# Centering a layer norm with a product on TensorE, and a new order of the work around it

**Trace summary.** The page is one execution under the profiler, slowest core; times in us unless marked ns, Lnnn a source line. Parts: engine busy times, 40 slices in busy tenths (PEclk is TensorE's granted clock), DMA queues, the critical chain, the costliest instruction groups (busy, mean ns, idle before and its releaser), DMA issues.

```text
span 692.3 us, 7685 instructions
## 1 busy us (share of the span) xinstructions
PE 504.4 (73%) x1968; PEld 325.5 (47%) x1969; DVE 444.9 (64%) x1015; ACT 330.0 (48%) x676; POOL 351.1 (51%) x281
## 2 busy tenths in 40 slices
PE   6999997671555447567979985676897887878780
PEld 4766665330233212123356753454564755646660
DVE  0679999977999999998167773666443343343110
ACT  2778888763334314354389984440422222232130
POOL 4324444302665437765133321223588878878875
PEclk9999999875555557998889997557999999999896
DMA  6424442547211124443000004552133333333333
GB/s 205 131 56 125 130 123 65 195 118 205 124 52 69 54 98 149 178 158 129 2 0 1 0 1 195 158 137 73 31 43 48 40 43 45 43 44 44 41 38 27
DMA packets 46305, 59.17 MB, mean 85 GB/s; under 512 B 10774, under 2 KB 39116, under 8 KB 45500
## 3 DMA queue, kind: packets, MB, share of 16 engines
q1 hardware_dynamic: 32016, 39.86, 18.4%
q0 software_dynamic: 12976, 17.99, 13.7%
q10 hardware_dynamic: 1276, 0.89, 0.5%
HBM read 38.25 MB, written 20.47 MB: 85 GB/s over the span
## 4 chain that ended last, share of the span: by engine, by line
POOL 26%; issue 23%; DVE 20%; PE 16%; DMA 6%; ACT 6%; DVEq 1%; ACTq 1%; PEldq 0%; PEld 0%; POOLq 0%; SPq 0%
POOL out L1796 12%; POOL work L1786 7%; DVE work L1096 4%; DVE xs L605 3%; POOL work L1230 2%; DMA x_rows<-work 2%; PE psum L355 2%; PE psum L529 2%; POOL work L1249 2%; PE psum L1835 2%; DVE psum L1072 1%; PE psum L250 1%; POOL work L1237 1%; DVE work L440 1%; ACT psum L946 1%
## 5 line engine op out<-in xcount | busy, mean ns | idle before, releaser
L1796 POOL DMA_INDIRECT out<-xs,work x64 | 100.8, 1575 | 27.8 <-issue 18.6
L1873 ACT ACTIVATE xs<-psum,vec 128x512 f32<-128x512 f32 x64 | 44.0, 687 | 103.5 <-PE psum L1825 101.9
L1773 DVE TENSOR_SCALAR_CACHE_REDUCE work<-psum,first 128x272 f32<-128x272 f32 x64 | 32.0, 500 | 86.9 <-PE psum L1766 86.9
L634 POOL TENSOR_SCALAR xs<-work,convw_s,vec 128x272 f32<-128x272 f32 x32 | 46.1, 1447 | 67.4 <-ACT work L561 67.4
L1786 POOL DMA_INDIRECT work<-x_rows,work x64 | 62.1, 970 | 30.9 <-issue 17.7
L1835 PEld LDWEIGHTS psum<-dt,xs 128*128 128x128 f32 x512 | 68.9, 211 | 3.3 <-issue 0.5
L1835 PE MATMUL psum<-dt,xs 128*128 128x128 f32 x512 | 68.8, 293 | 0.1
L878 PE MATMUL psum<-work,ident 128*128 128x272 f32 x64 | 34.9, 700 | 42.4 <-POOL work L1244 42.4
L952 ACT ACTIVATE psum<-first,vec 128x544 f32<-128x544 f32 (+1 forms) x28 | 24.9, 888 | 82.9 <-DVE first L1082 82.9
L1825 PE MATMUL psum<-work,dt 128*128 128x512 f32 x128 | 59.8, 593 | 0.8 <-DVE work L1776 0.8
L1766 PE MATMUL psum<-first,work 128*128 128x273 f32 x128 | 42.3, 426 | 10.9 <-DVE work L1756 9.7
(11 more groups left out here) (256 smaller groups left out, 1163.4 us busy)
## 6 DMA issues: line engine op xcount, KB each, us to landing
first<-patches_in SPq DMA_DIRECT2D x16, 432.0 KB, 3.6
dt<-w_in SPq DMA_DIRECT2D x2, 2048.0 KB, 11.0
dt_tab<-dt SPq DMA_DIRECT2D x16, 255.0 KB, 3.4
dt_tab<-dtx SPq DMA_DIRECT2D x16, 255.0 KB, 4.2
work<-bc_tab SPq DMA_DIRECT2D x8, 510.0 KB, 6.6
h_save<-work SPq DMA_DIRECT2D x1, 2176.0 KB, 8.2
work<-bc_head SPq DMA_DIRECT2D x2, 1088.0 KB, 12.1
work<-h_save SPq DMA_DIRECT2D x1, 2176.0 KB, 9.1
```

Of the source, the lines that this page charges most:

```text
L634: nc.gpsimd.tensor_scalar(both(xs, b)[:, h, :], xpad[s][:, h, 0:T], convw_s[:, h * KC:h * KC + 1], vec[:, V_CB + h:V_CB + h + 1], ALU.mult ...
L1796: pool.indirect_dma_start(out, bass.IndirectOffsetOnAxis(ap=idx[:, i:i + 1], axis=0), oute[u % 2][:, j, :], None, compute_op=ALU.add).then ...
L1873: nc.scalar.activation(hid[u % 2][:, f, :], bank[f][:, 0:UNIT], ACT.Gelu, bias=vec[:, V_B1 + u // 2 * FT + f:V_B1 + u // 2 * FT + f + 1]). ...
```

**Old kernel.**

| what | value |
|---|---|
| time, median of 3 runs | 688.55 us (687.09 to 688.89) |
| the profiled execution's own time | 694.07 us |
| span of the profiled execution | 692.3 us |
| PE (TensorE matmul) busy | 504.4 us, 73% |
| DVE (VectorE) busy | 444.9 us, 64% |
| ACT (ScalarE) busy | 330.0 us, 48% |
| POOL (GpSimd) busy | 351.1 us, 51% |
| L274 DVE, the subtraction of the mean, in the first stage | 16 of 432 ns, 6.9 us |
| L280 DVE, the scale, in the first stage | 16 of 431 ns, 6.9 us |
| L244 PE, the mean's product, in the first stage | 32 instructions, 11.7 us |
| last DVE instruction of the first stage (L469) | 161.18 us, lasts 0.72 us |

**Computes.**

```python
def _layernorm(x, axis=-1, eps=1e-05):
    m = jnp.mean(x, axis=axis, keepdims=True)
    v = jnp.var(x, axis=axis, keepdims=True)
    return (x - m) / jnp.sqrt(v + eps)

proj = jnp.einsum('bnp,dp->bnd', patches, W) + b
h = jnp.concatenate([jnp.concatenate([cls, proj], axis=1) + pos_emb, txt], axis=1)

xz = _layernorm(h) @ in_w.T + in_b
x_, z = (xz[..., :DI], xz[..., DI:])
xc = jax.lax.conv_general_dilated(x_.transpose(0, 2, 1), conv_w, window_strides=(1,), padding=[(K - 1, 0)],
                                  feature_group_count=DI, dimension_numbers=('NCH', 'OIH', 'NCH'))
x_ = (xc + conv_b[None, :, None]).transpose(0, 2, 1)
x_ = x_ * jax.nn.sigmoid(x_)
bcd = x_ @ xp_w.T + xp_b
B_s = bcd[..., :DS]
C_s = bcd[..., DS:2 * DS]
dt = jax.nn.softplus(bcd[..., 2 * DS:] @ dt_w.T + dt_b)
...  # the scan over tokens, output product, second norm, experts
```

**Patch.** The norm of the first stage gets its own class. TensorE multiplies the image by identity minus the mean matrix, so that bank 5 holds the centred values themselves; ACT squares them from that bank and DVE scales them from that bank into SBUF. DVE's subtraction is gone. The bank is held until the scale is done, where it was free after the subtraction. The identity moves from the late to the early loads, since DVE builds the matrix from it once.

All engines get a new order. The patch product now has lag 2 where it had lag 0, the norm has lag 2 throughout, where its products, squares, logarithm and exponential had lag 1 and its scale lag 3; the other lags stand. On DVE the step `series` is cut in two, with the convolution between the polynomial and the predicated copy, and the scale moves behind `total`. On PE `rows` comes ahead of the norm and `steps` last.

```diff
@@ -279,6 +279,27 @@
                 dve.wait_ge(self.rstd, b + 1)
                 dve.tensor_tensor(row(self.dst, b), row(self.dst, b), self.rsb[s], ALU.mult).then_inc(self.out, 1)
 
+        class CentredNorm(Norm):
+
+            def pe_mean(self, b, s):
+                pe = nc.tensor
+                if isinstance(b, int) and b == 0:
+                    pe.wait_ge(centre_ok, 1)
+                pe.wait_ge(self.src_ok, b + 1)
+                freed(pe, self.out, b, 1)
+                pe.matmul(bank[5][:, 0:T], centre, row(self.src, b), start=True, stop=True).then_inc(self.mean, 1)
+
+            def act_square(self, b, s):
+                act = nc.scalar
+                act.wait_ge(self.mean, b + 1)
+                freed(act, self.var, b, 2)
+                act.activation(self.sqb[s], bank[5][:, 0:T], ACT.Square).then_inc(self.sq, 1)
+
+            def dve_scale(self, b, s):
+                dve = nc.vector
+                dve.wait_ge(self.rstd, b + 1)
+                dve.tensor_tensor(row(self.dst, b), bank[5][:, 0:T], self.rsb[s], ALU.mult).then_inc(self.out, 1)
+
 
 
 
@@ -295,10 +316,12 @@
         tokr_s = m.take(P, rows=3)
         tokc_s = m.take(TI, rows=3)
         xpad = m.two(NH, T + KC - 1)
-        norm_in = Norm("norm_in", hT, xn, tok_ev, m)
+        centre = m.take(P)
+        centre_ok = sem("centre_ok")
+        norm_in = CentredNorm("norm_in", hT, xn, tok_ev, m, tok_ev)
         EARLY = [(tokw_s, tokw), (tokr_s, tok_rows), (tokc_s, tok_cols), (meanm[:, :], mean_c), (vec[:, :], vecs),
-                 (convw_s[:, :], convw)]
-        LATE = [(ident[:, :], ident_c), (xpw_s[:, :, :], xpw), (xprow_s[:, :, :], xprow), (xpb_s[:, :], xpb),
+                 (convw_s[:, :], convw), (ident[:, :], ident_c)]
+        LATE = [(xpw_s[:, :, :], xpw), (xprow_s[:, :, :], xprow), (xpb_s[:, :], xpb),
                 (dtw_s[:, :, :], dtw), (negA[:, :, :], alog), (outw_s[:, :, :], outw), (wr_s[:, :], wr),
                 (lane[:, :], place_c[:, 0:2]), (group[:, :], group_c), (below[:, :], below_c),
                 (steps[:, :, :], steps_c), (lowx[:, :], iota_c)]
@@ -326,6 +349,7 @@
                         mm = nc.tensor.matmul(bank[(4, 7)[a]][:, 0:NH * P], xprow_s[:, k, a * P:(a + 1) * P],
                                               dtw_s[:, k, :], start=(k == 0), stop=(k == NH - 1))
                     mm.then_inc(w_mm, 1)
+                pe.wait_ge(bcf_ev, 1)
                 for h in range(NH):
                     for k in range(NH):
                         mm = nc.tensor.matmul(bank[1][:, h:h + 1], dtw_s[:, k, h * P:(h + 1) * P],
@@ -338,6 +362,7 @@
                 pe.wait_ge(fold_ok, 1)
 
             def rows(b, s):
+                pe.wait_ge(x_ok, b + 1)
                 freed(pe, bcf_ev, b, 1)
                 apart(pe)
                 for k in range(NH):
@@ -367,7 +392,6 @@
                     act.wait_ge(w_mm, a + 1)
                     nc.scalar.copy(wdt[:, a, :], bank[(4, 7)[a]][:, 0:NH * P]).then_inc(w_ev, 1)
                 act.wait_ge(bias_ok, 2)
-                act.wait_ge(xph_ok, 3)
 
 
             def sp_a(b, s):
@@ -392,6 +416,8 @@
             def rows(b, s):
 
                 act.wait_ge(xp_mm, b + 1)
+                if isinstance(b, int) and b == 0:
+                    act.wait_ge(xph_ok, 3)
                 if not (isinstance(b, int) and b < 2):
                     act.wait_ge(head_kept[s], b * 8 - s * 8)
                     act.wait_ge(bc_kept[s], b * 16 - s * 16)
@@ -408,7 +434,7 @@
             return setup, sp_a, sp_e, sp_l, sp_q, rows
 
         def steps_dve(dve):
-            def setup(b, s):
+            def prepare(b, s):
                 if not (isinstance(b, int) and b == 0):
                     return
                 nc.vector.memset(xhalf[:, :], 1.0).then_inc(xph_ok, 1)
@@ -418,6 +444,10 @@
                 nc.vector.memset(series_at[:, :], -0.75 * THIRD_ROOT).then_inc(bias_ok, 1)
                 dve.wait_ge(late_in, 16 * len(LATE))
                 nc.vector.tensor_tensor(xph[:, :], xpb_s[:, :], xhalf[:, :], ALU.mult).then_inc(xph_ok, 1)
+
+            def setup(b, s):
+                if not (isinstance(b, int) and b == 0):
+                    return
                 dve.wait_ge(w_mm, NH + 1)
                 nc.vector.tensor_tensor(dt_bias[:, :], bank[1][:, 0:NH], vec[:, V_DTB:V_DTB + NH],
                                         ALU.add).then_inc(bias_ok, 1)
@@ -451,6 +481,8 @@
                 dve.wait_ge(dt_ser, b + 1)
                 nc.vector.scalar_tensor_tensor(dser[s], dser[s], 0.8125, both(dt, b), ALU.add, ALU.mult).then_inc(
                     ser_ok, 1)
+
+            def pick_series(b, s):
                 dve.wait_ge(ser_ok, b + 1)
                 dve.wait_ge(dt_mask, b + 1)
                 dve.wait_ge(dt_log, b + 1)
@@ -468,7 +500,7 @@
                 apart(dve)
                 nc.vector.tensor_tensor(both(dtx, b), both(dt, b), both(xs, b), ALU.mult).then_inc(dtx_ok, 1)
 
-            return setup, relu, small, series, total, times_x
+            return prepare, setup, relu, small, series, pick_series, total, times_x
 
         def head_rows(eng, lo, hi):
 
@@ -540,7 +572,7 @@
                                           inw_s[:, h * P:(h + 1) * P], row(xn, b), start=True, stop=True)
                 mm.then_inc(in_mm, 1)
             steps, rows = steps_pe(pe)
-            pipelined(pe, (norm_in.pe_mean, 1), (tok, 0), (inproj, 3), (norm_in.pe_var, 1), (steps, 6), (rows, 6))
+            pipelined(pe, (tok, 2), (rows, 6), (norm_in.pe_mean, 2), (inproj, 3), (norm_in.pe_var, 2), (steps, 6))
 
         def start_act(act):
             for dst, src in EARLY:
@@ -579,8 +611,9 @@
                 nc.scalar.activation(both(dtx, b), both(dtx, b), ACT.Exp, scale=-1.0).then_inc(c_sig, 1)
             setup, sp_a, sp_e, sp_l, sp_q, rows = steps_act(act)
             act.wait_ge(pads_ok, 2)
-            pipelined(act, (c_e, 5), (norm_in.act_square, 1), (c_l, 5), (evict, 0), (c_s, 5), (pad, 3),
-                      (norm_in.act_log, 1), (norm_in.act_exp, 1), (setup, 6), (sp_a, 6), (rows, 6), (sp_e, 6), (sp_l, 6), (sp_q, 6))
+            pipelined(act, (evict, 2), (c_e, 5), (c_l, 5), (norm_in.act_square, 2), (c_s, 5), (pad, 3),
+                      (norm_in.act_log, 2), (rows, 6), (norm_in.act_exp, 2), (setup, 6), (sp_a, 6), (sp_e, 6), (sp_q, 6),
+                      (sp_l, 6))
             act.wait_ge(h_saved, 16)
             head_rows(act, EARLY_ROWS, B)
 
@@ -590,6 +623,7 @@
             dve.wait_ge(consts_in, 16 * len(EARLY))
             nc.vector.tensor_scalar(nvec[:, :], vec[:, V_INB:V_INB + 2 * NH], -1.0, None, ALU.mult).then_inc(nvec_ok, 1)
             dve.wait_ge(pads_ok, 2)
+            nc.vector.tensor_tensor(centre, ident[:, :], meanm[:, :], ALU.subtract).then_inc(centre_ok, 1)
 
             def conv(b, s):
 
@@ -609,9 +643,9 @@
                 dve.wait_ge(c_sig, b + 1)
                 apart(dve)
                 nc.vector.tensor_tensor(both(xs, b), both(xs, b), both(dtx, b), ALU.mult).then_inc(x_ok, 1)
-            setup, relu, small, series, total, times_x = steps_dve(dve)
-            pipelined(dve, (relu, 7), (norm_in.dve_scale, 3), (small, 7), (norm_in.dve_center, 1),
-                      (series, 7), (conv, 4), (total, 7), (silu, 5), (times_x, 7), (setup, 6))
+            prepare, setup, relu, small, series, pick_series, total, times_x = steps_dve(dve)
+            pipelined(dve, (relu, 7), (small, 7), (series, 7), (conv, 4), (pick_series, 7), (silu, 5), (total, 7),
+                      (norm_in.dve_scale, 2), (times_x, 7), (setup, 6), (prepare, 5))
 
         def start_pool(pool):
             pool.wait_ge(batch_in[1], 32)
```

**Forecast.** The prediction took DVE (busy 16.64 of 17.00 us) to bound the first stage before the change and PE after it. Gains of 4.4 (full turns) + 3.5 (filling) + 0.8 (last turns) = 8.7 us gave 680 us, range 675 to 686 us.

**Outcome.** Faster: a run takes 0.96% less time than it did.

| | before | after |
|---|---|---|
| median of the timed runs, all of them | 691.83 us | 685.21 us |
| ratio to before, 95% interval | | 0.9904 (0.9881 to 0.9926) |
| span of the profiled execution | 692.3 us | 683.8 us |
| first softplus step (DVE `relu`, image 0) starts | 40.29 us | 39.91 us |
| mean full turn, `relu` of image 1 to that of image 9, over 8 | 7.99 us | 7.68 us |

What follows compares the result with a forecast made beforehand.

Steps and rivals of the forecast that it cites:

- The direction: Whole kernel: faster by over 0.3% at chance 0.88, within 0.3% at 0.06, slower at 0.06.
- the filling: First stage's filling turns: patch product two turns nearer, 7.9 us at most; with longer turns of 4.3 us, 3.5 us kept.
- the last turns: First stage's last turns, without patches: keep most of their length, their missing waits give about 0.8 us.
- The subtraction's place on VectorE, 0.35 us, and the copy's wait of 0.18 us go from every full turn: DVE in full turns: subtraction's 0.35 us and predicated copy's 0.18 us wait for the polynomial go, giving 7.28 us a turn.
- A full turn took 7.81 us: First stage before the change: one full turn taken as 91.96 - 84.15 = 7.81 us.
- TensorE becomes the limit, and a turn takes 7.4 us: Full turns after: PE's unchanged work, 7.37 us a turn, becomes the limit; 7.4 us taken.
- the forecast 7.28 us: Full turn of the first stage by DVE's work after losing the subtraction and the copy's wait: 7.28 us.
- the full turns: First stage, some 11 turns carrying norm and softplus together: 0.4 us less each, 4.4 us in all.
- The scan is otherwise unchanged: Scan after the first stage: starts earlier by the summed gain and is otherwise unchanged.
- The other side, a norm loop that does not fit into a turn: Norm's loop through three engines with one bank: full turn 8.1 us, filling gains nothing, kernel 692 us; slower had chance 0.06.

**Why the prediction was right in its sum and wrong in its terms.**

The time was forecast as 680 us against 688.55, 8.6 us less; measured are 6.6 us less (685.21 against 691.83 us, ratio 0.9904, interval 0.9881 to 0.9926). The direction held and the size lies inside the stated range, but most of its terms have another value or another cause than was said. That the sum came out is partly luck: the filling gave 3.1 us less than its term, the last turns 1.8 us more than theirs.

The main cause of the outcome: the first stage ends at 154.82 us instead of 161.90 us, by 4.1 us between the first and the twelfth softplus step, 2.6 us in the last turns and 0.4 us in the filling. The full turns are shorter because the norm's subtraction left VectorE: with it put back into the new order, the full turn was 8.08 us instead of 7.68 us, the stage ended at 159.67 us and the kernel took 0.9994 of the time before. The last turns are shorter because the product for B and C and its eviction no longer stand ahead of the softplus's exponential: with them put back, the last turns took 34.3 us instead of 30.5 us and the full turn 8.18 us, the stage ended at 165.71 us, and the ratio was 0.9969 with an interval that reaches 1.001. So in the new order either one undone leaves no gain that the times show. The centred product alone in the old order, with the B/C product in its old place, does gain something: 0.9944 of the time before (full turn 7.57 us, stage end 160.39 us), with an interval of 0.9906 to 0.9983 that overlaps that of the whole change. What the new order adds to it is 5.6 us at the end of the stage: the first softplus step comes 3.6 us earlier, the stretch to the twelfth is 1.2 us and that of the last turns 0.7 us shorter.

- **"The subtraction's place on VectorE, 0.35 us, and the copy's wait of 0.18 us go from every full turn": right.** With the subtraction put back into the new order a full turn was 0.40 us longer. The centred product alone, in the old order and with the copy's wait still there, took it from 7.99 to 7.57 us. The scale costs the same from the bank as from SBUF (431 ns before, 432 ns after) and the square less (430 ns before, 378 ns after).
- **"A full turn took 7.81 us": misread.** Two starts of the convolution that lie 7.81 us apart were taken for the turn. Full turns alternated between 7.80 and 8.18 us, since VectorE's work was longer in every second one (the product of `dt` and x 0.92 us instead of 0.72, the convolution 2.71 instead of 2.55). The mean is 7.99 us. In the kernel after, the long instructions are gone: on average the product of `dt` and x took 743 ns instead of 812 and each of the convolution's six instructions 493 ns instead of 508, together about 0.16 us a turn that nobody forecast. They are gone in the kernel with the subtraction back too (719 and 496 ns); why was not tested.
- **"TensorE becomes the limit, and a turn takes 7.4 us": wrong.** The step that failed takes the engine with the most work left for the limit and its own work for the turn. The turn takes 7.68 us and is a loop: ScalarE's softplus steps, eviction, SiLU's exponential and logarithm and the norm's square, then TensorE's variance and its product for `dt`, for which ScalarE waits. In each turn TensorE and ScalarE wait about 0.4 us and VectorE about 0.3 us. Moving the eviction and the square forward in ScalarE's order, with the same work on every engine, brought 7.23 us, with VectorE busy in all of it (57.82 of 57.83 us in eight turns), so that TensorE's 7.4 us was no limit either; VectorE's own work came out near the forecast 7.28 us; putting the B/C eviction into the chain brought 8.18 us; taking away only the centred product's wait for the eviction left 7.68 us. The two errors (0.18 us too low before, 0.28 us too low after) nearly cancelled, by luck: 4.4 us were forecast for the full turns, and 4.1 us came between the first and the twelfth softplus step. The Trainium skill ("Perfetto Trace Analysis", section "Optimization Strategy") advises to look for the gaps of the engine that one optimizes for and for the semaphores they wait on. The trace agrees in part: TensorE was busy 95% of the time, and its gap of about 0.4 us in every turn told the loop from a full engine. The wait that stood in the gap did not name the link that closed the loop, since taking it away left the turn at 7.68 us.
- **"The filling gives 3.5 us": wrong by nearly all of it.** The first softplus step came 0.4 us earlier. Five turns lie before the weights' setup instead of seven, as was said, but they take (33.57 - 6.59) / 5 = 5.4 us instead of (33.86 - 6.40) / 7 = 3.9 us, where 4.3 us and a longer first one were assumed. Patch product, eviction, centred product, input product and variance now follow one another inside a turn, 4.57 us at the least, and the first turn took 6.4 us and the second 6.0 us, in which the second patch product took 2.87 us instead of 1.74. The new norm has a price in the filling at the old lags too: the centred product in the old order had its first softplus step at 43.51 us, against 40.29 us, about half of it by a second patch product of 3.25 us instead of 1.74 and 1.2 us in a turn in which TensorE waited for the scale that frees the bank.
- **"The last turns keep most of their length and give 0.8 us": undersized.** They gave 2.6 us. In the kernel before, the B/C product ran behind the product for `dt` while TensorE was at half clock (granted 0.50 from 145 to 150 us; the products took 2.02 and 3.96 us), and ScalarE and then VectorE waited for them. Its last turns on VectorE, from the timeline before:

```profile
150.39 0.91 DVE L440 TENSOR_SCALAR work<-psum,dt_bias 128x272 f32<-128x272 f32 x2 [1.02 <-ACT dt L377]
152.59 0.44 DVE L447 TENSOR_SCALAR work<-dt 128x544 int32<-128x544 f32 x1 [1.29 <-ACT dt L384]
153.95 0.73 DVE L452 SCALAR_TENSOR_TENSOR work<-work,dt 128x544 f32<-128x544 f32 x1 [0.91 <-ACT work L406]
```

and the same steps of the kernel after:

```profile
144.79 0.91 DVE L470 TENSOR_SCALAR work<-psum,dt_bias 128x272 f32<-128x272 f32 x2 [0.24 <-ACT dt L401]
...
145.63 0.44 DVE L477 TENSOR_SCALAR work<-dt 128x544 int32<-128x544 f32 x1
...
146.45 0.72 DVE L482 SCALAR_TENSOR_TENSOR work<-work,dt 128x544 f32<-128x544 f32 x1 [0.37 <-ACT work L432]
```

  3.2 us of waits became 0.6 us; the first of the three, 1.02 us, goes back to the product for `dt` and the other two to the B/C product ahead of the exponential. With the B/C product back behind the product for `dt`, the stretch from the twelfth softplus step to the end of the stage took 34.3 us instead of 30.5 us; with the new order but the subtraction back it took 29.1 us, and with the centred product alone in the old order 31.3 us, against 33.15 us before. So it is mostly the order that shortens the last turns, and in it the place of the B/C product.
- **"The scan is otherwise unchanged": nearly.** Between the end of the stage and the end of the span lie 530.4 us before and 529.0 us after; over the seven kernels profiled this stretch varied from 526.0 to 530.4 us. The 1.4 us are within that spread and no cause is claimed for them. The timed gain, 6.6 us, is below the 8.5 us between the two spans because the profiled execution of the kernel before was itself a long one: it took 694.07 us, 2.2 us over its median, and that of the kernel after 685.55 us, 0.3 us over its own.
- **The other side, a norm loop that does not fit into a turn (8.1 us a turn, 692 us in all)**, did not come, but it was close: a loop did set the turn, and in the new order with the subtraction back or the B/C product late it took 8.08 and 8.18 us, and no gain was left to show.

**What to carry to other kernels.**

When three engines are each busy over 90% of a pipelined turn, the shortest turn can be longer than the largest sum of work (here 7.68 us against VectorE's 7.23 us): follow one image's step around all in-order queues until it returns to its engine, and compare that loop with the turn. What stands in an in-order queue between two links of the loop counts nearly in full, whoever needs it (an eviction of 0.57 us put there made the turn 0.50 us longer), so moving a step that nobody waits for out of the way can be worth as much as removing work. Lags that are shortened to start earlier also put steps in series in the filling turns, so the number of turns saved must be priced with the new, longer turn (here five turns of 5.4 us in place of seven of 3.9 us, which saved almost nothing).

**What the runs showed of the hardware that was not expected.**

The second patch product, 12 matmuls, took 1.74 us in the kernel before, which started it at 12.33 us, and about double in all the others: 2.87 us in the kernel after (at 13.39 us) and 3.25 us in the two kernels with the centred product in the old order and with the patch product at lag 1 (at 11.8 us), and in those with the subtraction back, with the two moves on ScalarE and with the B/C product late (at 13.82, 14.85 and 14.86 us). One stretch is shown below, first in the kernel before and then in the kernel after (length, then busy us and instructions of TensorE's matmuls and weight loads, VectorE, ScalarE and GpSimd, granted clock, DMA share, GB/s):

```profile
14.00:18.00 4.00, 4.00 (x23) 2.75 (x21) 0.79 (x2) 2.14 (x6) 3.77 (x8) 1.00 0.91 282
```

```profile
14.00:18.00 4.00, 3.63 (x15) 3.05 (x14) 0.44 (x1) 0.61 (x3) 3.58 (x7) 0.60 0.62 175
```

The granted clock was 1.00, the level of 2.4 GHz, in the one, and 0.60, mostly the level of 1.2 GHz, in the other. Just before, TensorE had stood still for 0.54 and 0.49 us in the kernel after and for 0.44 us in the kernel before; whether those pauses made the difference was not tried. The column does not tell all: from 10 to 14 us it reads 1.00 in the kernel with the patch product at lag 1, whose second patch product took 3.25 us there. The Trainium skill ("TensorE: Matmul & The Clock Gate", section "What's actually happening") describes the throttled clock as the default state, which activity releases. The trace agrees: the first patch product takes 3.21 to 3.25 us in each of these kernels, and later ones 1.74 us.

Reading the operand from a PSUM bank instead of SBUF changed the scale on VectorE by 1 ns (431 to 432 ns for 272 columns) and the square on ScalarE from 430 to 378 ns. The Trainium skill ("VectorE: DVE Perf Modes", section "The TRN2 errata — SBUF-src ops pay a fixed extra latency per instruction") has a table by which ScalarE needs 52 cycles less from PSUM; at the 1.2 GHz of that table this is an estimated 43 ns, near the measured 52 ns. By the same table VectorE would need 62 cycles more from PSUM, an estimated 65 ns at 0.96 GHz; the scale, which reads one operand from each memory, does not show it, and the measurement decides.
